# Graph layers with edge sums: groups of three units in the middle, and the table stores moved to GpSimd with three buffers

## The edit

36 units behind the 22 groups of four (units 88 to 123) are taken as 12 groups of three, in both aggregations; the other 72 stay in 36 groups of two, 70 groups in all. The order of the edges on the host follows. The rounds that hold groups of three (and one or two more on some engines) are written out as straight code, not as a loop. The place of a group's row offset is stored per unit rather than per pair of units. In the table stage the stores of the second table are issued by GpSimd, not ScalarE, and the buffer between has three slots, not two. Core of the diff:

```diff
 FOURS = 22
+THREES = 12
 IN_FOURS = FOURS * 4
-GROUPS = FOURS + (NG - IN_FOURS) // 2
+IN_THREES = THREES * 3
+PAIR_0 = (IN_FOURS + IN_THREES) // 4
+GROUPS = FOURS + THREES + (NG - 4 * PAIR_0) // 2
+SIZES = [4] * FOURS + [3] * THREES + [2] * (GROUPS - FOURS - THREES)
+FIRST = [sum(SIZES[:g]) for g in range(GROUPS)]
+BEHIND = {4: [(0,), (1,), (2,), (3,)], 3: [(0,), (1,), (2, 3)], 2: [(0, 1), (2, 3)]}
+PARTS = [(4, 0, FOURS), (3, FOURS, FOURS + THREES), (2, FOURS + THREES, GROUPS)]
...
+        def where(i, s, r=None):
+
+            if r is not None:
+                return i, r, s, 4
+            if not isinstance(i, int) or i >= PAIR_0:
+                return i * 2 - 2 * PAIR_0 + FOURS + THREES + s // 2, s // 2, s % 2, 2
+            w = FOURS + ((i - FOURS) * 4 + s) // 3
+            return w, w % 2, i * 4 + s - FIRST[w], 3
+
+        def size_behind(w, size):
+
+            return SIZES[w - 1] if isinstance(w, int) and w > 0 else size
...
+                for i in range(FOURS, PAIR_0 + lag):
                     for s in range(4):
                         step(i, s, None)
+                with pool.Fori(PAIR_0 + lag, NT) as i:
+                    for s in range(4):
+                        step(i, s, None)
+
+            due_b = {FIRST[w] + SIZES[w] + 3: w for w in range(GROUPS)}
+            due_d = {FIRST[w + 2] + 5 if SIZES[w + 1] > 2 else FIRST[w + 1] + 7: w for w in range(GROUPS - 2)}
...
+                if known and k in due_b:
+                    add_sums(FIRST[due_b[k]], due_b[k] % 2, due_b[k], first=due_b[k] == 0)
+                if not known and r is not None and s == 3:
+                    add_sums(k - B_SLOTS - 3, 1 - r, i - 1)
+                if not known and r is None and s % 2 == 1:
+                    add_sums(k - B_LAG, s // 2, where(i - 1, s)[0])
                 gather_waits(bm, i, s, k, bm.summed, TJ)
                 for j in range(TJ):
                     gather_tile(bm, table0, s, j)
@@ -695,7 +705,12 @@
             steps_ahead(1, step_b)
             for w in range(GROUPS - 2, GROUPS):
                 add_sums(NG - 2 * (GROUPS - w), w % 2, w)
+            for n in range(NT):
+                pool.wait_ge(e_upc, n + 1)
+                pool.dma_start(table1[n * P:(n + 1) * P, :], up_t[:, n % 3, :]).then_inc(e_out[n % 3], 16)
             pool.wait_ge(bm.added, GROUPS * 16)
+            for s in range(3):
+                pool.wait_ge(e_out[s], (NT + 2 - s) // 3 * 16)
             barrier(pool, 2)
...
-                    if s == 0 and not (first and k == 0):
-                        stage_sums(group(i - 1, 3, four_behind), 1 - r if four_behind else 1, first=first and k <= 8)
-                    if s == 2 and not four:
-                        stage_sums(group(i, 0, False), 0)
-                    if closes(s, four):
-                        w, s2 = group(i, s, four), r if four else s // 2
-                        place_matrix(w, i * 2 + s // 2, s2, first=first and k < 4)
+                    w, s2, at, size = where(i, s, r)
+                    if at == 0 and not (first and k == 0):
+                        stage_sums(w - 1, 1 - s2, first=first and k <= 8)
+                    if at == size - 1:
+                        place_matrix(w, k, s2, first=first and k < 8)
                         copy_sums_b(k, w, s2)
                     if not last:
...
-                if 0 <= n - 3 < NT:
-                    m = n - 3
-                    act.wait_ge(e_upc, m + 1)
-                    act.dma_start(table1[m * P:(m + 1) * P, :], up_t[:, m % 2, :]).then_inc(e_out[m % 2], 16)
...
-                    if m >= 2:
-                        act.wait_ge(e_out[m % 2], m // 2 * 16)
-                    nc.scalar.activation(up_t[:, m % 2, :], psum[:, 3 + m % 2, :], ACT.Identity,
+                    if m >= 3:
+                        act.wait_ge(e_out[m % 3], m // 3 * 16)
+                    nc.scalar.activation(up_t[:, m % 3, :], psum[:, 3 + m % 2, :], ACT.Identity,
                                          scale=scale2[:, m:m + 1]).then_inc(e_upc, 1)
 
-            for n in range(NT + 3):
+            for n in range(NT + 2):
                 e_step(n)
-            for s in range(2):
-                act.wait_ge(e_out[s], (NT + 1 - s) // 2 * 16)
             barrier(act, 2)
 
             act.sem_inc(dm.x_copied, 1)
...
-                    if s == 0 and four_behind and not (isinstance(i, int) and i == 1):
-                        copy_o(dm, i - 2, r)
-                    if opens(s, four):
-                        copy_sums(dm, group(i, 0, False) if s else group(i - 1, 3, four_behind), k)
-                    if s == 1 if four else s % 2 == 0:
-                        copy_T(dm, group(i, 0, False) if s == 2 else group(i - 1, 3, four_behind))
-                    if s % 2 == 1 and not four:
-                        copy_o(dm, group(i, 0, False) if s == 3 else group(i - 1, 3, four_behind),
-                               0 if s == 3 else 1 - r if four_behind else 1)
+                    if at == 0 and size_behind(w, size) > 2 and not (isinstance(w, int) and w == 1):
+                        copy_o(dm, w - 2, s2)
+                    if at == 0:
+                        copy_sums(dm, w - 1, k)
+                    if at == (1 if size > 2 else 0):
+                        copy_T(dm, w - 1)
+                    if at == 1 and size == 2:
+                        copy_o(dm, w - 1, 1 - s2)
...
-                if closes(s, four):
-                    if not first:
-                        dve.wait_ge(dm.T, group(i, s, four))
-                    nc.vector.tensor_scalar(place[:, r if four else s // 2, :], iota_n[:, :],
-                                            at_w[:, bass.ds(i * 2 + s // 2, 1)], None, ALU.is_equal
+                w, s2, at, size = where(i, s, r)
+                if at == size - 1:
+                    if not (isinstance(w, int) and w == 0):
+                        dve.wait_ge(dm.T, w)
+                    nc.vector.tensor_scalar(place[:, s2, :], iota_n[:, :], at_w[:, bass.ds(k, 1)], None, ALU.is_equal
...
-                    if s == 0 and not (first and k == 0):
-                        place_group(group(i - 1, 3, four_behind), 1 - r if four_behind else 1, first=first and k <= 4)
-                    if s == 2 and not four:
-                        place_group(group(i, 0, False), 0)
-                    sum_tiles(i, s, k, group(i, s, four), four)
+                    if at == 0 and not (first and k == 0):
+                        place_group(w - 1, 1 - s2, first=first and k <= 4)
...
-                    if four:
-                        if s < 2:
-                            place_half(i - 1, 1 - r, s)
+                    for half in BEHIND[size][at]:
+                        if half < 2:
+                            place_half(w - 1, 1 - s2, half)
                         else:
-                            maps_half(i - 1, s - 2)
-                    else:
-                        w0 = group(i, 0, False) if s >= 2 else group(i - 1, 3, four_behind)
-                        for half in range(2):
-                            if s % 2 == 0:
-                                place_half(w0, 0 if s else 1 - r if four_behind else 1, half)
-                            else:
-                                maps_half(w0, half)
-                sum_sides(dm, s, k, w, first=opens(s, four), final=closes(s, four))
+                            maps_half(w - 1, half - 2)
+                sum_sides(dm, s, k, w, first=at == 0, final=at == size - 1)
```

More of the change, by code:

```diff
@@ L48 @@
 assert NG % B_SLOTS == 0 and NG == NT * B_SLOTS and NG % D_SLOTS == 0 and NG % 2 == 0 and NT % 2 == 1
-assert FOURS % 2 == 0 and 4 <= FOURS < NT - 4
+assert FOURS % 2 == 0 and THREES % 4 == 0 and 4 <= FOURS and PAIR_0 < NT - 4 and sum(SIZES) == NG
 DEAD_TILES = [(t, t // 8 * 8 + t % 2 * 4 + t % 8 // 2) for t in range(N_EDGES // P, NG * TJ)]
@@ L62, in gnn_kernel @@
     left = [nc.dram_tensor(f"left{j}", (LIST_ROWS, 1), I32, kind="Internal").ap() for j in range(TJ)]
-    sides = nc.dram_tensor("sides", (NW, SIDES), I32, kind="Internal").ap()
+    sides = nc.dram_tensor("sides", (NG, SIDES), I32, kind="Internal").ap()
     hidden = nc.dram_tensor("hidden", (NG, P, HALF), F32, kind="Internal").ap()
@@ L174, in gnn_kernel @@
         low = sb("low", [GROUPS, SIDES], I32)
+        low_4 = sb("low_4", [GROUPS, 4 * SIDES], I32)
         high = sb("high", [GROUPS, 4 * SIDES], I32)
@@ L315, in gnn_kernel @@
         e_T, e_Tc, e_up, e_upc = sem("e_transposed"), sem("e_transposed_copied"), sem("e_up_products"), sem("e_up_copied")
-        e_out = [sem(f"e_table_out{s}") for s in range(2)]
+        e_out = [sem(f"e_table_out{s}") for s in range(3)]
         net_feat_in = [sem(f"net_feat_in{s}") for s in range(2)]
@@ L425, in store_meta @@
                 sp.wait_ge(s_meta_made, 1)
-                for r in range(2):
-                    sp.dma_start(meta[r, 0:IN_FOURS].rearrange("(p c) -> p c", c=4), meta_t[0:FOURS, r, :]
```

(129 more changed lines are left out.)

15 lines of the change are left out of this document (6 added, 9 removed).

## The program it belongs to

```python
edge_index = jnp.stack([src, dst])        # 100000 edges, 6250 nodes, sorted by dst; dst = 6250 * u**2
h = jnp.maximum(_layernorm(x, axis=-1), 0.0)                                       # x: (6250, 512) f32
# first layer
agg = jax.ops.segment_sum(h[src], dst, num_segments=N)
h1 = h @ W_self + b_self + (agg / deg) @ W_neigh
h1 = layer_norm(h1) * gamma + beta
x = x + (jnp.where(h1 >= 0, h1, alpha * h1) + h)
# second layer
h = jnp.maximum(_layernorm(x, axis=-1), 0.0)
x0, x1 = _lin_irreps(h[:, :128], h[:, 128:].reshape(N, 128, 3), W_up0, W_up1)
w1, w2, w3, w4 = split(silu_mlp(edge_feats) @ W_mlp4)                              # per edge, 4 x 128
s0, s1 = x0[sender], x1[sender]
m0 = concat([w1 * s0 * y0, w4 * einsum('eum,em->eu', s1, y1) / SQRT3])             # y0, y1: edge_attrs
m1 = concat([(w2 * s0)[:, :, None] * y1[:, None, :], w3[:, :, None] * s1 * y0[:, None, :]])
msg0, msg1 = segment_sum(m0, receiver), segment_sum(m1, receiver)
x = x + _lin_irreps(msg0, msg1, W_out0, W_out1) / 10.0
```

## The kernel as it stood

| | |
|---|---|
| median of 3 runs | 2656.31 us (2655.82 to 2661.92) |
| profiled execution | 2646.58 us, span 2645.0 us |
| TensorE busy | 2360.4 us, 89% of the span |
| VectorE, ScalarE, GpSimd busy | 1755.8, 1267.1, 1765.7 us |
| mean granted clock | 0.935 of full speed |
| start of the gathers of the first aggregation | about 280 us |
| table stage | last pieces 1411 to 1457 us |
| second aggregation | about 1462 us to the end |

### Its profile

The page is one execution under the profiler, slowest core; times in us unless marked ns, Lnnn a source line. Parts: engine busy times, 40 slices in busy tenths (PEclk is TensorE's granted clock), DMA queues, the critical chain, the costliest instruction groups (busy, mean ns, idle before and its releaser), DMA issues.

```text
span 2645.0 us, 60756 instructions
## 1 busy us (share of the span) xinstructions
PE 2360.4 (89%) x16503; PEld 1237.0 (47%) x16503; DVE 1755.8 (66%) x3888; ACT 1267.1 (48%) x3788; POOL 1765.7 (67%) x1808
## 2 busy tenths in 40 slices
PE   7897887887877887878888899999999999999998
PEld 3443443443433443334457355555555555555554
DVE  5653001113444556667883799999999999999996
ACT  3443555555555555556556333333334444444443
POOL 1034777777777777777740677777777777777773
PEclk9898889889888888889899899999999999999999
DMA  8876888888899999999984788888888888888875
GB/s 246 224 237 200 239 238 243 243 252 259 271 269 259 259 266 273 271 284 288 292 253 180 201 223 225 229 229 230 230 232 218 212 212 213 213 210 213 213 211 113
DMA packets 327047, 619.92 MB, mean 234 GB/s; under 512 B 99239, under 2 KB 154121, under 8 KB 326793
## 3 DMA queue, kind: packets, MB, share of 16 engines
q0 software_dynamic: 149600, 453.73, 62.3%
q1 hardware_dynamic: 110757, 123.41, 15.3%
q10 hardware_dynamic: 66640, 42.18, 5.2%
HBM read 486.62 MB, written 132.51 MB: 234 GB/s over the span
## 4 chain that ended last, share of the span: by engine, by line
PE 53%; POOL 12%; DMA 12%; issue 11%; DVE 7%; ACT 2%; POOLq 2%; ACTq 1%; SPq 0%; DVEq 0%
PE psum L1578 15%; PE psum L1599 9%; PE psum L1589 7%; PE psum L1552 6%; PE psum L1613 6%; POOL rows_alone L630 5%; POOL work L630 5%; DMA rows_alone<-table,src_idx 5%; PE psum L1430 3%; PE psum L1410 3%; PE psum L1444 2%; DMA left<-id,pos 1%; DMA src_idx<-in_src_g 1%; DMA work<-table,src_idx 1%; DMA work<-in_x 1%
## 5 line engine op out<-in xcount | busy, mean ns | idle before, releaser
L630 POOL DMA_INDIRECT rows_alone<-table,src_idx x784 | 780.5, 996 | 261.3 <-issue 214.1
L630 POOL DMA_INDIRECT work<-table,src_idx x784 | 774.8, 988 | 269.0 <-issue 221.0
L1578 PE MATMUL psum<-late,big 64*128 64x512 f32 x1568 | 408.9, 625 | 2.1 <-DVE big L1301 2.0
L1444 PE MATMUL psum<-net 128*128 128x256 f32 (+1 forms) x1176 | 368.6, 435 | 8.3 <-ACT net L825 7.5
L1301 DVE TENSOR_TENSOR big<-psum,work 128x768 f32<-128x768 f32 x392 | 369.5, 943 | 0.0
L1301 DVE TENSOR_TENSOR big<-psum,rows_alone 128x768 f32<-128x768 f32 x392 | 369.5, 943 | 0.0
L1236 DVE TENSOR_SCALAR deg<-late 128x1 f32<-128x1 f32 x49 | 7.5, 154 | 499.0 <-DMA late<-acc 495.4
L825 ACT ACTIVATE net<-psum 128x256 f32<-128x256 f32 x588 | 195.9, 380 | 250.3 <-PE psum L1444 244.5
L1599 PE MATMUL psum<-big 128*32 128x256 f32 x4704 | 289.7, 379 | 0.0
L1410 PE MATMUL psum<-rows_alone,pick 128*32 128x512 f32 x784 | 133.4, 759 | 149.1 <-DMA rows_alone<-table,src_idx 145.0
L1444 PEld LDWEIGHTS psum<-net 128*128 128x128 f32 (+1 forms) x1176 | 201.6, 198 | 130.8 <-issue 114.2
(11 more groups left out here) (198 smaller groups left out, 3157.9 us busy)
## 6 DMA issues: line engine op xcount, KB each, us to landing
hidden<-net ACTq DMA_DIRECT2D x98, 256.0 KB
big<-hidden SPq DMA_DIRECT2D x196, 128.0 KB, 3.7
acc<-work POOLq DMA_DIRECT2D x76, 256.5 KB
out<-big POOLq DMA_DIRECT2D x76, 256.0 KB
acc<-late SPq DMA_DIRECT2D x50, 256.5 KB, 4.2
out<-late SPq DMA_DIRECT2D x50, 256.0 KB, 3.4
late<-acc SPq DMA_DIRECT2D x49, 256.5 KB
work<-in_x SPq DMA_DIRECT2D x49, 256.0 KB, 3.0
```

The source lines that it names most:

```text
L630: nc.gpsimd.indirect_dma_start(rows[s][:, j * D:(j + 1) * D], None, table, bass.IndirectOffsetOnAxis(ap=src_idx[s][:, j:j + 1], axis=0)).t ...
L1444: nc.tensor.matmul(psum[:, 5 + n, 0:HALF], w, h, start=True, stop=True).then_inc(net_layer[n], 1)
L1578: nc.tensor.matmul(psum[:, 2 * i2 + a, :], h3_in[part, s, i2 * P:(i2 + 1) * P], w4_sb[part, :], start=True, stop=True).then_inc(x_.weights, 1)
```

## Timing with the edit

Faster: a run takes 1.6% less time than it did.

The changed kernel takes 2615.94 us (median of 4 runs, 2610.52 to 2617.95) against 2659.05 us before (4 runs, 2655.82 to 2661.92): ratio 0.9835, 95% interval 0.9814 to 0.9856, which is 38 to 49 us less. Its profiled execution took 2610.52 us, with a span of 2609.0 us, 36 us under the span of before. The profiled execution of before (2646.58 us) was 9 us faster than the fastest of the four runs beside it, so the two traces show a little less than the medians do.

A forecast was written before the change was run, and what follows sets the result against it. The prediction took TensorE as the limit in the second aggregation's pairs and GpSimd as the pace in the first aggregation. Its terms, -24 - 8 - 8 + 8 = -32 us, gave 2656 - 32 = 2624 us, range 2606 to 2644.

The forecast's parts named there:

- Second aggregation: forecast -24 us: Second aggregation, where TensorE limits the pairs: six groups fewer, at 3.96 us of placing and output steps each, save 24 us.
- The guess that VectorE stays just below TensorE in the threes: Second aggregation: the full 24 us come only because TensorE stays just above VectorE, busy 484.67 of 498 us in the fours.
- The forecast's aside: Second aggregation: a unit of a group of three keeps about 0.7 us more TensorE work than one of four.
- First aggregation: forecast -8 us: First aggregation, paced by GpSimd: six accumulating stores fewer, at 1.3 us each, save 8 us, perhaps less.
- Table stage: forecast -8 us: Table stage: a third buffer takes away most of ScalarE's 11.6 us of waits, and ScalarE stops issuing stores; 8 us saved.
- second cause: Table stage: ScalarE no longer stops to issue stores, and GpSimd is idle there; no size of its own within the 8 us.
- First stage: forecast +8 us: First stage: about one more flagged unit, 0 to 2, its scatters on the chain at 11.6 us for one; plus 8 us on average.
- the way to a slower kernel that the forecast named: Four or more units flagged (over 45 us), leftovers above 128 adding a pass in both aggregations: about 2675 us; slower, chance 0.05.

## Afterwards

### Why the prediction was right, and where its terms were off

The main cause of the 38 to 49 us is that six groups fewer are placed and stored in both aggregations. With the groups of three alone the kernel took 2624.25 us against 2654.38, ratio 0.9896 (22 to 33 us less); with the new table stores alone it took 2644.25 us, ratio 0.9965 (6 to 13 us less). The forecast, 32 us less, had the direction, the two mechanisms and the larger part right. That its total came near is partly luck: in the pair of traces its four terms measured -19.7, -12.5, -9.1 and +8.5 us, which is -32.8, because the first was forecast too large and the second too small. The medians lie 43 us apart and the two traces 36; what makes up the rest is not settled, but the two parts of the change, each run alone, make 37 us together.

- **Second aggregation: forecast -24 us, measured -19.7.** The step said that six groups fewer save TensorE 6 x 3.96 us, as it sets the pace in the pairs. It does: the pairs run at 6.190 us a unit before and after, and TensorE is busy for all of the 202 us that the 36 units of threes took. What was off is the cost of a group of three. Its eight placing products are done in two halves, on two units. The chain of waits in the threes (start, us, what) shows one period of three units, 1991.54 to 2008.41; L1560 are a group's output products, L1621 half of its placing products, and the other lines are the work of each unit:

```profile
1991.54 2.00 PE psum L1586 x8
1993.54 1.98 PE psum L1560 x16
1995.52 0.99 PE psum L1597 x8
1996.52 1.29 PE psum L1607 x24
1997.81 1.92 PE psum L1586 x8
1999.73 1.09 PE psum L1621 x8
...
2003.11 1.92 PE psum L1586 x8
2005.03 1.09 PE psum L1621 x8
...
2008.41 2.00 PE psum L1586 x8
```

  A half costs 1.09 us, so both cost 2.18 where one block of 16 costs 1.98; with 0.08 more at L1586, three units take 16.87 us. The forecast's sum would be 3 x 6.19 - 1.98 = 16.59. The 0.28 us apart, times 12 groups, are 3.4 of the missing 4.3 us; another 1.0 is that the same 36 units took 221.8 us before, not 36 x 6.19 = 222.8. A run with half of the output products left out showed the same price from the other side: a block of 8 records held TensorE for 1.08 us, one of 16 for 1.98.
- **The guess that VectorE stays just below TensorE in the threes: right.** With half of the output products left out, the threes fell from 5.62 to 5.45 us a unit, and VectorE was busy for all of the time. So 5.45 is its floor, and a group of three stands 0.17 us a unit above it. Fours (5.44) are at it already: with half of the output products they still took 5.43. The forecast's aside, that a unit of a group of three has about 0.7 us more TensorE work than one of a group of four, does not follow from its own price: 3.96 / 3 - 3.96 / 4 is 0.33 us, and 0.66 is the step from pairs to threes. It entered no sum.
- **First aggregation: forecast -8 us, measured -12.5 in the 36 units (197.2 against 209.7 us).** Over all traces, with the threes it was 196.3 to 200.1 us, without them 208.2 and 209.7, so -11 on average. GpSimd sets the pace, as forecast. A gather behind a store starts 2.26 us after the last one, otherwise 1.25 us (medians), so six stores are 6 us. The forecast took 1.3 us each from the mean of all transfers. What it had at nothing is the rest. Before, GpSimd also stood still ahead of these stores, 4.4 us in all for ScalarE's copy of a group's sums (in the second trace with pairs there it stood 2.2 us, for nothing that the trace shows); with the threes it stood 0.0 us in all six traces. And inside a unit the gathers start 1319 ns apart in the pairs of before and 1281 to 1307 ns in the threes, 3 us over the 108 gaps in the mean. Why they do is not settled. With stores of half the width they were no closer (1307 ns) and the 36 units took 200.1 us, so it is not the stores' bytes.
- **Table stage: forecast -8 us, measured -9.1, but from larger terms than it had.** The step took its 8 us from ScalarE's 11.6 us of waiting for stores, which a third slot was to take away, and named as a second cause, without a price, that ScalarE no longer issues them. The waits stayed at 9.0 us. With three slots but ScalarE still issuing, the 49 copies spanned 86.3 us, against 89.5 before; with both changes they spanned 73.6, since the copies stand 1.34 us apart instead of 1.64. So the second cause, not the waits, made most of the gain, with the third slot needed for it by the estimate that out of two slots a store issued by GpSimd would allow a copy only every 1.69 us. That is 16 us in all, and about 6 were given back: GpSimd now comes to the barrier last, and its drain of 6.11 us lies on the chain. With the drain moved ahead of the stores it was gone from the chain, and TensorE started behind the barrier 6.1 us earlier, counted from the last store's issue. The forecast had no term for it.
- **First stage: forecast +8 us, measured +8.5 in this pair, about +5 in general.** One unit more is flagged, 10 instead of 9, as forecast. The forecast's price for one was 11.6 us, the longest step of the chain, and its 8 us stood for a mean over 0 to 2 units; that it matched is luck. The first gather started at 254.0 and 253.6 us in the two traces with nine, and at 254.3 to 262.5 us (mean 258.7) in the six with ten. The loop of scatters itself grew by about 9 us, from 90 to 93 us to about 100, but the traces with ten began it at 137.2 to 141.3 us, those with nine at 143.1 and 140.4. The leftover pass stayed a single one, so the way to a slower kernel that the forecast named did not open.

### What to carry to other kernels

Price a saving by the block in which the work is done, not by its instruction: on TensorE 8 of these records cost 1.08 us and 16 cost 1.98, so work that is cut in pieces to even out a pipeline costs a little at every cut. When an engine that copies also issues stores, look at the distance from copy to copy before looking at its waits: with three slots the distance fell by 0.30 us when the issue went to an idle engine, while the waits hardly moved. Count the slots by the time from one issue to the next use of the same slot, here 3.38 us. And when a transfer moves to another engine, follow that engine to the next barrier, since it may now be the one that the barrier waits for.

### What the runs showed of the hardware

- GpSimd's drain behind its table stores took 6.11 and 6.64 us on the chain in two kernels. Placed ahead of the stores it took 6.94 us, but beside other work, and left the chain. Where GpSimd issued no table store, it took 2.63 and 5.21 us, off the chain too, so the stores are not needed for it. ScalarE's drain at the same place is too short to stand out (0.02 us in the run where ScalarE issued the stores out of three slots).
- An accumulating store from GpSimd, 128 rows, held it for 1.0 us at 513 and at 256 columns alike.
- A plain store of 128 x 512 f32 landed 2.3 us after its issue from GpSimd and 2.0 us after its issue from ScalarE (medians of 49).
- After the barrier the granted clock in the leftover pass was 0.61 in one trace and 0.53 in another, and two products there took 0.50 and 0.81 us. Of the 6.1 us gained at the barrier 4.4 were left at the first unit. Why the clock differed is not shown.
